# Convolution in TensorE's projection, B's rows replicated by DMA, the drive in PSUM, additions released later

**Profiler page.** One profiled execution on the slowest core, in us unless ns is written; L12 is line 12 of the kernel. 1 busy time (PEld: TensorE's weight loads), 2 busy tenths in 40 slices (PEclk: granted clock), 3 DMA queues, 4 the chain that ended last, 5 costly groups with the idle time before them and its releaser, 6 DMA issues. The chain is left out here.

```text
span 3065.2 us, 29041 instructions
## 1 busy us (share of the span) xinstructions
PE 2849.3 (93%) x9873; PEld 1727.6 (56%) x9873; DVE 2747.1 (90%) x2605; ACT 1789.9 (58%) x2427; POOL 812.3 (27%) x374
## 2 busy tenths in 40 slices
PE   8999999999999999999999999999999999999742
PEld 7888888888888884444444444444444444444421
DVE  7888888888888871399999999999999999999998
ACT  6888888888888870355444444444444544445542
POOL 5100000000000002044444444444444444444444
PEclk9999999999999999999999999999999999999855
DMA  9999999999999999776666667666666766675400
GB/s 340 360 365 377 373 365 378 371 368 378 372 367 378 365 327 325 264 243 235 223 232 231 226 233 243 227 231 225 234 231 236 234 229 223 234 240 195 117 7 7
DMA packets 207432, 828.31 MB, mean 270 GB/s; under 512 B 19186, under 2 KB 79524, under 8 KB 206772
## 3 DMA queue, kind: packets, MB, share of 16 engines
q1 hardware_dynamic: 206612, 825.81, 75.3%
q0 software_dynamic: 672, 0.65, 0.1%
HBM read 816.14 MB, written 10.24 MB: 270 GB/s over the span
## 5 line engine op out<-in xcount | busy, mean ns | idle before, releaser
L1048 PE MATMUL acc<-adjb,node_h 128*128 128x512 f32 (+1 forms) x3120 | 1378.5, 590 | 0.0
L466 POOL TENSOR_TENSOR ysum<-ysum,weighted 128x1024 f32<-128x1024 f32 (+1 forms) x320 | 741.8, 2318 | 1148.7 <-DVE hist L869 1104.1
L804 DVE TENSOR_TENSOR adj_lo<-adjb,adj_hi 128x1536 fp32r<-128x1536 f32 (+1 forms) x520 | 888.5, 1728 | 165.8 <-ACT adj_hi L544 161.3
L1048 PEld LDWEIGHTS acc<-adjb,node_h 128*128 128x128 f32 x3120 | 599.9, 193 | 649.7 <-issue 624.4
L544 ACT ACTIVATE adj_hi<-adjb 128x1536 fp32r<-128x1536 f32 (+1 forms) x520 | 745.6, 1452 | 167.5 <-DMA adjb<-in_adj_main 82.3
L869 DVE TENSOR_TENSOR_SCAN hist<-decay,state,drive 128x512 f32<-128x512 f32 (+1 forms) x640 | 793.2, 1278 | 1.8 <-issue 0.4
L602 ACT ACTIVATE decay<-dt,Aneg_c 128x512 f32<-128x512 f32 (+1 forms) x640 | 419.5, 703 | 331.4 <-DVE hist L869 328.0
L1039 PE MATMUL acc<-adj_hi,item_lo 128*128 128x512 f32 (+1 forms) x1560 | 607.8, 390 | 4.7 <-DVE adj_lo L804 4.2
L1040 PE MATMUL acc<-adj_lo,item_hi 128*128 128x512 f32 (+1 forms) x1560 | 599.9, 385 | 0.0
L1041 PE MATMUL acc<-adj_hi,item_hi 128*128 128x512 f32 (+1 forms) x1560 | 599.9, 385 | 0.0
L884 DVE TENSOR_TENSOR weighted<-hist,c_all 128x1024 f32<-128x1024 f32 (+1 forms) x320 | 378.7, 1183 | 5.7 <-PE c_all L1103 5.6
(11 more groups left out here) (128 smaller groups left out, 1703.9 us busy)
## 6 DMA issues: line engine op xcount, KB each, us to landing
adjb<-in_adj_main SPq DMA_DIRECT2D x988, 768.0 KB, 5.8
adjb<-in_adj_last SPq DMA_DIRECT2D x52, 408.0 KB, 4.2
x_in<-in_x SPq DMA_DIRECT2D x19, 256.0 KB, 6.7
x_dram<-x_s SPq DMA_DIRECT2D x19, 256.0 KB, 6.7
x_in<-x_dram SPq DMA_DIRECT2D x19, 256.0 KB, 4.8
out_rows<-x_in SPq DMA_DIRECT2D x19, 256.0 KB, 5.2
node_h<-in_featT SPq DMA_DIRECT2D x3, 1280.0 KB, 9.2
adjr<-in_adj_rest SPq DMA_DIRECT2D x38, 32.0 KB, 5.4
```

The lines of the kernel that those rows point to most:

```text
L466: nc.gpsimd.tensor_tensor(y, y, weighted[m % 2][:, :, 0:w], ALU.add).then_inc(summed, 1)
L804: nc.vector.tensor_tensor(adj_lo[:, slot, :, 0:w], adjb[:, slot, :, 0:w], adj_hi[:, k % SPLIT, :, 0:w].bitcast(F32), ALU.subtract).then_in ...
L1048: ins = nc.tensor.matmul(acc[par][:, 0:w], node_h[:, cols], adjb[:, slot, j, 0:w], start=(t == 0), stop=False)
```

**Starting point.**

- median of 3 runs: 3067.49 us (3067.2 to 3068.01)
- profiled execution, its time: 3067.31 us
- profiled execution, its span: 3065.2 us
- PE busy: 2849.3 us (93%)
- DVE busy: 2747.1 us (90%)
- ACT busy: 1789.9 us (58%)
- POOL busy: 812.3 us (27%)
- DMA: 828.31 MB, mean 270 GB/s
- DVE scans (L869): 640, 793.2 us, mean 1278 ns
- DVE `weighted` (L884): 320, 378.7 us, mean 1183 ns
- DVE `drive` (L853): 320, 373.5 us, mean 1167 ns
- DVE convolution (L950): 120, 82.7 us, mean 752 ns
- POOL additions (L466): 320, 741.8 us, mean 2318 ns

**Computes.**

```python
h = relu(adj @ x @ gcn_w + gcn_b); h = layernorm(h) * ln_g + ln_b
xz = h @ w_in                       # 128 -> 512
xc, z = xz[:, :256], xz[:, 256:]
xpad = pad(xc, 3 rows ahead)
u = silu(sum(xpad[k:k + L] * conv_w[:, k] for k in range(4)) + conv_b)
dbc = u @ w_xp                      # 8 of dt, 16 of B, 16 of C
dt = softplus(dbc[:, :8] @ w_dt + b_dt)
dA = exp(dt[:, :, None] * A[None])              # 256 x 16 states
dBu = dt[:, :, None] * B[:, None, :] * u[:, :, None]
hst = dA * hst + dBu ; ys = hst @ C             # a scan over the rows
out = x + ((ys + u * D_skip) * silu(z)) @ w_out
```

**Modification.** The weights of the input projection are multiplied by the four taps of the convolution beforehand, and PE computes the convolved `xc` as four shifted projections summed in PSUM (24 products for a chunk in place of 6). The six DVE instructions of the convolution and ScalarE's copies and first taps go away; SiLU reads PSUM. The projections of `z` move from step 7 to step 8. B's 16 rows are stored to DRAM and loaded back, two at a time, broadcast to all partitions, on ScalarE's DMA queue, in place of 16 PE products a round. `drive` is one buffer in PSUM in place of two in SBUF, so each `drive` waits for the scans of the step before its own. POOL's addition of state m waits for DVE's `weighted` and the front work of the same step, in place of the next step's scans. PE's copy of C's row is made one step earlier.

```diff
+LAST_FRONT = {2: "centre", 4: "scaled", 5: "norm_lo", 10: "bc_rest", 11: "bc_low", 12: "dt_sum", 13: "dtu"}
...
+        b_rep = place("layer1", "b_rep", [P, BSLOTS, 2, CW])
...
-        b_all = [bank(f"b_all{i}") for i in range(2)]
+        drive = ctx.enter_context(nc.psum_tensor("drive", [P, HALF, CW], F32))
...
-            def add_up(c, m, nxt, par):
+            def add_up(c, m, par, f, t):
 
                 if c is None:
                     return
                 pool.wait_ge(weighed, c * NS + (m + 1))
-                if m + 1 < NS:
-                    pool.wait_ge(scanned, c * NS + (m + 2))
-                elif nxt is not None:
-                    pool.wait_ge(scanned, nxt * NS + 1)
+                if t is not None and m == 2:
+                    pool.wait_ge(gated, t + 1)
+                if f is not None and m in LAST_FRONT:
+                    pool.wait_ge(front_dve, dve_at(f, LAST_FRONT[m]))
...
+            def store_b(c):
+
+                act.wait_ge(front_act, act_at(c, "b_rows"))
+                if c >= 2:
+                    act.wait_ge(drive_ready, (c - 1) * NS)
+                w = width(c)
+                nc.scalar.dma_start(b_dram[c % 2, :, 0:w], rest_s[32:32 + NS, 0:w]).then_inc(b_stored, 16)
+
+            def load_b(c, m):
+
+                if c is None:
+                    return
+                k = (c * NS + m) // 2
+                act.wait_ge(b_stored, (c + 1) * 16)
+                if k >= BSLOTS:
+                    act.wait_ge(drive_ready, 2 * (k - BSLOTS + 1))
+                w = width(c)
+                nc.scalar.dma_start(b_rep[:, k % BSLOTS, :, 0:w],
+                                    b_dram[c % 2, None, m:m + 2, 0:w].broadcast_to([P, 2, w])
+                                    ).then_inc(b_in[k % BSLOTS], 16)
...
+                    if n % 2 == 1:
+                        load_b(*scan_index(s, f, n + 3))
...
-                    if n == 6:
+                        if f >= 1:
+                            act.wait_ge(front_pe, pe_at(f - 1, "z1"))
+                        for part in (norm_hi, norm_lo):
+                            if f >= 1:
+                                nc.scalar.activation(part[:, 0:PAST], part[:, CW:CW + PAST],
+                                                     ACT.Copy).then_inc(front_act, 1)
+                            else:
+                                nc.scalar.activation(part[:, 0:PAST], ident[:, 0:PAST], ACT.Copy,
+                                                     scale=0.0).then_inc(front_act, 1)
+                        act.wait_ge(front_act, act_at(f, "tail_lo"))
+                        nc.scalar.activation(norm_hi[:, PAST:PAST + w], h_s[:, 0:w], ACT.Copy).then_inc(front_act, 1)
+                    if n == 7:
                         for h in range(HALF):
                             act.wait_ge(front_pe, pe_at(f, f"xc{h}"))
-
-                            act.wait_ge(conv_tail, f + 1)
-                            nc.scalar.activation(xc[:, h, TAPS - 1:TAPS - 1 + w], misc[h][:, 0:w],
-                                                 ACT.Copy).then_inc(front_act, 1)
+                            nc.scalar.activation(u[par][:, h, 0:w], misc[h][:, 0:w], ACT.Silu,
+                                                 bias=conv_b_c[:, h:h + 1]).then_inc(front_act, 1)
+                        nc.scalar.preload_act_table_set(EXP_LN)
+                    if n == 8:
+                        act.wait_ge(front_act, act_at(f, "u1"))
...
+                        if f >= 1:
+                            act.wait_ge(b_stored, f * 16)
+                        nc.scalar.activation(rest_s[32:64, 0:w], misc[0][32:64, 0:w], ACT.Copy).then_inc(front_act, 1)
                         if f >= 2:
                             act.wait_ge(c_spread, (f - 1) * NS)
                         nc.scalar.activation(parts[par][:, 0:w], misc[0][:, 0:w], ACT.Copy).then_inc(front_act, 1)
                         act.wait_ge(front_dve, dve_at(f, "bc_rest"))
                         nc.scalar.activation(parts[par][64:128, 0:w], rest_s[64:128, 0:w],
                                              ACT.Copy).then_inc(front_act, 1)
+                        store_b(f)
...
-                dve.wait_ge(b_spread, c * NS + (m + 1))
+                k = (c * NS + m) // 2
+                dve.wait_ge(b_in[k % BSLOTS], (k // BSLOTS + 1) * 16)
                 if m == 0:
                     dve.wait_ge(front_dve, dve_at(c, "dtu"))
-
-                if m >= 2 or c >= 1:
-                    dve.wait_ge(scanned, c * NS + (m - 1))
-                w = width(c)
-                nc.vector.tensor_tensor(drive[m % 2][:, :, 0:w], dtu[par][:, :, 0:w],
-                                        b_all[m % 2][:, None, 0:w].broadcast_to([P, HALF, w]),
+                if c == 0 and m == 0:
+                    dve.wait_ge(item_kept, NC)
+
+                if m >= 1 or c >= 1:
+                    dve.wait_ge(scanned, c * NS + m)
+                w = width(c)
+                nc.vector.tensor_tensor(drive[:, :, 0:w], dtu[par][:, :, 0:w],
+                                        b_rep[:, k % BSLOTS, m % 2:m % 2 + 1, 0:w].broadcast_to([P, HALF, w]),
                                         ALU.mult).then_inc(drive_ready, 1)
...
-                                                       drive[m % 2][:, h, 0:w], state[:, m, h:h + 1],
...
-                    if n == 7:
-
-                        dve.wait_ge(front_act, act_at(f, "tap1"))
-                        for k in range(TAPS - 1):
-                            for h in range(HALF):
-                                j = k * HALF + h
-                                if j >= HALF:
-                                    dve.wait_ge(front_dve, dve_at(f, f"conv{j - HALF}"))
-                                nc.vector.scalar_tensor_tensor(
-                                    out=u[par][:, h, 0:w], in0=xc[:, h, k:k + w], scalar=conv_w_c[:, h, k:k + 1],
-                                    in1=u[par][:, h, 0:w], op0=ALU.mult, op1=ALU.add).then_inc(front_dve, 1)
-
-                        dve.wait_ge(front_dve, dve_at(f, "conv5"))
-                        nc.vector.tensor_copy(xc[:, :, 0:TAPS - 1], xc[:, :, w:w + TAPS - 1]).then_inc(conv_tail, 1)
+                        nc.vector.tensor_tensor(norm_lo[:, PAST:PAST + w], h_s[:, 0:w],
+                                                norm_hi[:, PAST:PAST + w].bitcast(F32), ALU.subtract).then_inc(front_dve, 1)
...
-            def in_product(q, w):
-
-                o, cols = misc[q % HALF][:, 0:w], slice(q * P, (q + 1) * P)
-                nc.tensor.matmul(o, w_in_lo[:, cols], norm_hi[:, 0:w], start=True, stop=False)
-                nc.tensor.matmul(o, w_in_hi[:, cols], norm_lo[:, 0:w], start=False, stop=False)
-                return nc.tensor.matmul(o, w_in_hi[:, cols], norm_hi[:, 0:w], start=False, stop=True)
-
-            def spread(c, m, dst, sel, par, done):
-
-                w = width(c)
-                nc.tensor.matmul(dst[m % 2][:, 0:w], pick[:, sel + m, :], parts[par][:, 0:w], start=True,
-                                 stop=True).then_inc(done, 1)
+            def three(o, hi_w, lo_w, first, last, past, w):
+
+                hi, lo = norm_hi[:, past:past + w], norm_lo[:, past:past + w]
+                nc.tensor.matmul(o, lo_w, hi, start=first, stop=False)
+                nc.tensor.matmul(o, hi_w, lo, start=False, stop=False)
+                return nc.tensor.matmul(o, hi_w, hi, start=False, stop=last)
+
+            def conv_product(h, w):
+
+                cols = slice(h * P, (h + 1) * P)
+                for k in range(TAPS):
+                    ins = three(misc[h][:, 0:w], w_conv_hi[:, k, cols], w_conv_lo[:, k, cols], k == 0, k == TAPS - 1, k, w)
+                return ins
+
+            def gate_product(h, w):
+
+                cols = slice(h * P, (h + 1) * P)
+                return three(misc[h][:, 0:w], w_z_hi[:, cols], w_z_lo[:, cols], True, True, PAST, w)
+
+            def spread_c(c, m, par):
+
+                if m >= 2 or c >= 1:
+                    pe.wait_ge(weighed, c * NS + (m - 1))
+                if m == 0:
+                    pe.wait_ge(front_dve, dve_at(c, "bc_low"))
+                    if c == 0:
+                        pe.wait_ge(pick_ready, 1)
+                w = width(c)
+                nc.tensor.matmul(c_all[m % 2][:, 0:w], pick[:, m, :], parts[par][:, 0:w], start=True,
+                                 stop=True).then_inc(c_spread, 1)
 
             def one_round(a, f, s, t, par):
                 for n in range(STEPS):
                     if s is not None:
 
-                        if n >= 2 or s >= 1:
-                            pe.wait_ge(weighed, s * NS + (n - 1))
-                        spread(s, n, c_all, NS, 1 - par, c_spread)
-                    c, m = scan_index(s, f, n + 2)
-                    if c is not None and not (n + 2 >= NS and f is None):
-                        if m == 0:
```

(100 more changed lines are left out.)

17 lines of the change are left out of this document (removed).

**Forecast.** VectorE was taken to set the second layer's pace, with TensorE nearly as full; 7 us kept in 18 full rounds plus some 5 us in the last rounds, about 12 us, gave 3055 us, range 3012 to 3090 us.

**After the run.** Run time went up by 1.4%.

The changed kernel takes 3111.67 us (median of 4 runs, 3111.32 to 3112.38) against 3067.69 us for the kernel before on the same chip: ratio 1.0144, 95% interval 1.0126 to 1.0161. It is 44.0 us slower.

What follows compares the result with a forecast made beforehand.

Steps and rivals of the forecast that it cites:

- The convolution's 4.6 us on VectorE: Second layer, VectorE: removing six convolution instructions of 0.766 us frees 4.6 us a round, most turning into a step 10 wait.
- 0.4 us in each of 18 rounds, 7 us: Second layer, full rounds: the part of the convolution's 4.6 us kept as gain after the wait for the projection.
- About 28 us: Second layer: TensorE's time from normalised input until B and C come out in step 10, equal to VectorE's today.
- costs about 0.12 us a step: Second layer, VectorE: each drive product waits for the scans just before it; some 1.9 us a round lost.
- what the additions, moved under the scans, give back: Second layer: scans no longer stretched from 2.45 to 2.59 us by POOL's addition; up to 0.14 us a step back.
- A full round of 89 us: Second layer: round length used as base, with VectorE busy 88.77 us and TensorE 85.20 us of it.
- Some 5 us in the last rounds: End of the second layer, where no adjacency product remains: some 5 us gained.
- The strongest way to the other side: Second layer: late B rows or TensorE's lump delaying more than step 10; round 1 us longer, 3085 us; slower overall 0.30.

**Why the prediction was wrong.**

I forecast 3055 us, 12 us faster, with a range of 3012 to 3090 us; it is 3111.67 us, 44.0 us slower. The losses are two, of about the same size.

**The first layer, 21 us, not in the prediction at all.** I argued only about the second layer, since the first layer's code does not change. The change deletes a tile of 32 bytes a partition that lay ahead of the first layer's large operands, and `item_hi`, `item_lo` and `adj_hi` start at 32 past a multiple of 64 from then on. TensorE's products there are back to back, so they pay for it directly: 1560 groups of three products slow down by about 13 ns each. With 32 spare bytes in the tile's place the changed kernel took 3090.81 us in place of 3111.67; with 32 bytes added to the kernel before, that took 3089.6 us in place of 3067.69. TensorE's granted clock is 1.00 in the first layer of both kernels, so it is not the clock.

**The second layer, 23 us: the convolution's time came back as a wait, and the single drive buffer cost more than the additions gave.**

- The convolution's 4.6 us on VectorE turn mostly into a wait for the projection in step 10, and 0.4 us in each of 18 rounds, 7 us, are kept: the mechanism was right, the 7 us were not there. Taking the convolution off VectorE saves 4.4 us a round from start to start. The 24 products in one step of TensorE, the lump, hold back B and C, and VectorE then waits for 4.6 us in step 10. With six adjacency tiles moved from that step and the next to earlier and later ones, the wait fell to 1.4 us, the round by 3.2 us, and the time from 3090.81 by 50.5 us, to 3040.28 us.
- "About 28 us" from the normalised input to B and C, for TensorE after and for VectorE before: right to 1 us. From the end of `norm_lo` (VectorE's last work on the normalised input) to `dt_pair` (its first on the projection's result, in step 10) VectorE took 27.9 us before, and the way over TensorE takes 28.7 us. That 0.8 us a round is already more than the 0.4 us that was to be kept.
- The single drive buffer "costs about 0.12 us a step" and roughly cancels what the additions, moved under the scans, give back: this step failed. I took the gap from a pair of products (0.03 us after the end, with an overlap of 0.09 us lost). After a scan it is 0.10 us, and with the lost overlap of 0.08 us it is 0.18 us a step, 2.9 us a round in place of 1.9. The gain was 1.8 us at most: scans of 2.44 us in place of 2.59, front work of 1.22 us in place of 1.41. One drive buffer in place of two, and nothing else, took the kernel before from 3067.5 to 3090.8 us, 1.1 us a round. The changed kernel with its convolution back on VectorE and the first layer's addresses of before took 3088.0 us, so without the convolution on TensorE B's DMA, PSUM and the order of the additions neither cost nor gave much.
- "A full round of 89 us": wrong, that was the length of a stretch of the profile. The round is 91 us. It did not turn the forecast, but it made me expect 2985 us where the other dealing of the tiles gave 3040.
- "Some 5 us in the last rounds": right. From the `dt_pair` of chunk 17 to the end it is 258.1 us in place of 262.6, 4.5 us less. The first front, which was not in the sum, takes 5.0 us more and cancels it: VectorE has no scans yet to do while TensorE works through the lump. With the convolution alone moved to TensorE, this stretch was 4.2 us longer.
- The strongest way to the other side was that B's rows come late or that the lump delays more than step 10, and a round becomes 1 us longer. Neither happened: B's loads cost 0.9 us in all (4.8 us to land, started two steps ahead), and in full rounds VectorE waited in step 10 alone. That a round did become longer, by 1.5 us, has the other causes above, so the order of size was luck; and 21 us lay outside of all I had priced.

The main cause, outright: 20.9 us are the address of the first layer's operands, and 23.1 us are a second layer that gained 4.4 us a round and gave back 4.6 us in a wait for TensorE and 1.1 to 1.3 us through the single buffer and what came with it. The sum, 1.3 to 1.5 us a round, is what full rounds show (91.08 to 92.34 us between TensorE's last products, 90.97 to 92.45 us between two `dt_pair`). The two parts do not simply add: where TensorE sets the time, a faster VectorE would only wait longer. By the timelines 0.8 us of the 1.5 lie between `norm_lo` and `dt_pair`, which TensorE sets, and 0.7 us in the rest of the round, where the single buffer counts. The changed kernel with two drive buffers was not run. Which of the moved tiles (`item_hi`, `item_lo`, `adj_hi`, and those behind them) makes TensorE slower was not tried.

On the additions, the Trainium skill, "SBUF — State Buffer", section "Who interferes with whom", says that a VectorE instruction with two SBUF inputs contends with a GpSimd instruction that reads SBUF, and that one with at most one SBUF input, outside the modes that use both ports, does not. The traces agree: scans with both streams in SBUF took 2.59 us when they began under an addition and 2.45 us otherwise, and scans that read the drive from PSUM took 2.44 us with an addition of 2.35 us over nearly all of their time.

**What to carry to other kernels.**

When work moves from the engine that sets the pace to one that is nearly as full, ask in which step it lands and who waits behind it: the same work, dealt out so that the lump has room, turned 3090.8 us into 3040.3 us. A second buffer also pays between two instructions of one engine: without it each product here started 0.10 us after the scans, in place of 0.08 us ahead of their end, and the kernel lost 23.3 us. After an edit that adds or deletes a small tile, compare the addresses and the spacing of the products in stages that were not touched.

**What had not been expected of the hardware.**

- With three of TensorE's four operand tiles of the first layer starting 32 bytes past a multiple of 64, its fp32r products of 128 x 512 came some 2% slower: a chunk of the first layer took 56.6 us in place of 55.5 us (1164.8 - 89.8 and 1144.2 - 89.1, over 19). It is seen in two pairs of kernels, in either direction.
- An instruction of VectorE that waits for the scan just before it starts 0.10 us after that scan's end, where one that waits only for an older scan starts 0.08 us ahead of it.
